# Weights decoded by a chain of seven in-place passes, in ten slots, with the attention part reordered

## The edit

The table is now computed in place in one strand of seven passes on one tile buffer: PReLU (int to float), a linear pass written as an integer, a linear pass on the same bits read as float, one on the bits as integer, one as float, two PReLUs, and then the weighing. Linear pass 2 is on ScalarE for odd tiles and on VectorE for even ones. There are ten such buffers and three for scales. ScalarE issues the scale loads, SyncE the code loads. Tile 0 is decoded in three pieces. In the attention part x is loaded first, the two batch rows are staggered, x is added by TensorE in PSUM, and several copies are split between VectorE and ScalarE.

```diff
...
+BEND1 = (0.125, -0.5203959345817566, 1.388720154762268)
+POWER2 = (10555756.0, 29379618.0)
+LOG3 = (0.7173372507095337, 1.3423804500027408e-38)
+POWER4 = (1.3260139226913452, -11932905.0)
+LOG5 = (8.257475852966309, -1.8798795567944632e-37)
+BEND6 = (2.980232594040899e-08, -1.5576887130737305, 0.9027972221374512)
+BEND7 = (1.9999966621398926, -0.4235730469226837, 0.4257930517196655)
+OFFSET = 0.22301249206066132
+UNIT = 1.5787800550460815
...
-    CODE_SLOTS, SCALE_SLOTS, Y_SLOTS, Z_SLOTS = 3, 2, 4, 3
+    SLOTS, SCALE_SLOTS = 10, 3
...
+    def pieces(k):
+        if k == 0:
+            return [(0, GU), (GU, 2 * GU), (2 * GU, COLS)]
+        return [(0, cols(k))]
+    def count(k, i=None):
+        return sum(len(pieces(j)) for j in range(k)) + (len(pieces(k)) if i is None else i + 1)
+    def power2_on_act(k):
+        return k % 2 == 1
...
-        code = [sb(f"code{s}", [P, COLS], I32) for s in range(CODE_SLOTS)]
+        w = [sb(f"w{s}", [P, COLS]) for s in range(SLOTS)]
         scale = [sb(f"scale{s}", [P, COLS]) for s in range(SCALE_SLOTS)]
-        ys = [sb(f"y{s}", [P, COLS]) for s in range(Y_SLOTS)]
-        zs = [sb(f"z{s}", [P, COLS]) for s in range(Z_SLOTS)]
...
+        def load_scales(engine, k):
+            src = scales[k] if k < FULL else half_scales
+            for i, (a, b) in enumerate(pieces(k)):
+                for h in range(2):
+                    engine.dma_start(scale[k % SCALE_SLOTS][h * BLOCK:(h + 1) * BLOCK, a:b],
+                                     src[h:h + 1, a:b].to_broadcast([BLOCK, b - a])).then_inc(
+                                         scale0_in[i] if k == 0 else scale_in[k % SCALE_SLOTS], 16)
...
+            for k in range(TILES):
+                if k >= SLOTS:
+                    sp.wait_ge(down_done, k - SLOTS + 1)
+                elif k >= ATT_SLOT:
+                    sp.wait_ge(kv_done, B)
+                    sp.wait_ge(rden_turned, B)
                 src = codes[k] if k < FULL else half_codes
...
-                    sp.wait_ge(z2_ready, k + 2 - CODE_SLOTS)
-                    load_codes(k + 1)
-                sp.wait_ge(w_ready, k - SCALE_SLOTS + 1)
-                load_scales(k)
...
+                for i, (a, b) in enumerate(pieces(k)):
+                    sp.dma_start(wt_int(k, i), src[:, a:b]).then_inc(code0_in[i] if k == 0 else code_in[k % SLOTS], 16)
             for m in range(B):
...
+                sp.wait_ge(y_ready, 2 * m + 1)
+                sp.dma_start(out[m][:, 0:WIDE], x1[m][:, 0:WIDE]).then_inc(y_stored, 16)
...
+            def bend1(k, i=0):
                 if k >= TILES:
                     return
...
+                if k == 0:
+                    act.wait_ge(code0_in[i], 16)
+                else:
+                    act.wait_ge(code_in[k % SLOTS], 16 * (k // SLOTS + 1 - (k % SLOTS == 0)))
+                a, b, slope = BEND1
+                nc.scalar.activation(wt(k, i), wt_int(k, i), ACT.Prelu, bias=b, scale=a, alpha=slope).then_inc(bend1_done, 1)
+            def power2(k, i=0):
+                if k >= TILES or not power2_on_act(k):
+                    return
+                act.wait_ge(bend1_done, count(k, i))
+                a, b = POWER2
+                nc.scalar.activation(wt_int(k, i), wt(k, i), ACT.Identity, bias=b, scale=a).then_inc(power2_act_done, 1)
+            def bend6(k, i=0):
                 if k >= TILES:
                     return
...
+                act.wait_ge(log5_done, count(k, i))
+                a, b, slope = BEND6
+                nc.scalar.activation(wt(k, i), wt_int(k, i), ACT.Prelu, bias=b, scale=a, alpha=slope).then_inc(bend6_done, 1)
+            def bend7(k, i=0):
+                if k >= TILES:
+                    return
+                act.wait_ge(bend6_done, count(k, i))
+                a, b, slope = BEND7
+                nc.scalar.activation(wt(k, i), wt(k, i), ACT.Prelu, bias=b, scale=a, alpha=slope).then_inc(bend7_done, 1)
...
+            def scales_in(k):
+                if k >= TILES:
+                    return
+                if k >= SCALE_SLOTS:
+                    act.wait_ge(w_ready, count(k - SCALE_SLOTS))
+                load_scales(nc.scalar, k)
...
+            exp_q(0)
             exp_k(0)
...
             copy_ctxT(0)
+            exp_q(1)
+            widen_b(0)
+            bend1(0, 0)
+            copy_expkT(0)
+            bend1(0, 1)
+            copy_ctxT(1)
             exp_k(1)
...
+            bend1(0, 2)
+            bend6(0, 0)
+            bend7(0, 0)
             copy_expkT(1)
...
-                make_z0(k + 1)
+            bend6(0, 1)
+            widen_b(1)
+            scales_in(0)
+            scales_in(1)
+            bend1(1)
+            scales_in(2)
+            power2(1)
+            bend7(0, 1)
+            bend6(0, 2)
+            bend7(0, 2)
+            normalise_b(0)
+            copy_x1(0)
+            bend1(2)
+            copy_xTa(0)
+            copy_xTa(1)
+            normalise_b(1)
+            bend6(1)
+            bend7(1)
+            bend1(3)
+            power2(3)
+            copy_x1(1)
+            silu_gate(0)
+            bend6(2)
+            bend7(2)
+            bend1(4)
+            scales_in(3)
+            bend6(3)
+            silu_gate(1)
+            bend7(3)
+            bend1(5)
+            scales_in(4)
+            scales_in(5)
+            power2(5)
+            for k in range(4, TILES):
                 silu_gate(k - 2)
-                make_y0(k + 1)
-                make_z3(k)
-                make_y1(k)
+                bend6(k)
+                bend7(k)
+                bend1(k + 2)
+                power2(k + 2)
+                scales_in(k + 2)
             silu_gate(TILES - 2)
             silu_gate(TILES - 1)
+            for m in range(B):
+                act.wait_ge(y_ready, 2 * m + 2)
+                act.dma_start(out[m][:, WIDE:N], x1[m][:, WIDE:N]).then_inc(y_stored, 16)
...
+            def power2(k, i=0):
+                if k >= TILES or power2_on_act(k):
+                    return
+                dve.wait_ge(bend1_done, count(k, i))
+                nc.vector.tensor_scalar(wt_int(k, i), wt(k, i), POWER2[0], POWER2[1], ALU.mult, ALU.add).then_inc(power2_dve_done, 1)
+            def log3(k, i=0):
                 if k >= TILES:
                     return
...
+                if power2_on_act(k):
+                    dve.wait_ge(power2_act_done, count_act(k, i))
+                else:
+                    dve.wait_ge(power2_dve_done, count_dve(k, i))
+                nc.vector.tensor_scalar(wt(k, i), wt(k, i), LOG3[0], LOG3[1], ALU.mult, ALU.add).then_inc(log3_done, 1)
+            def power4(k, i=0):
                 if k >= TILES:
                     return
...
+                dve.wait_ge(log3_done, count(k, i))
+                nc.vector.tensor_scalar(wt_int(k, i), wt_int(k, i), POWER4[0], POWER4[1], ALU.mult, ALU.add).then_inc(power4_done, 1)
+            def log5(k, i=0):
+                if k >= TILES:
+                    return
+                dve.wait_ge(power4_done, count(k, i))
+                nc.vector.tensor_scalar(wt(k, i), wt(k, i), LOG5[0], LOG5[1], ALU.mult, ALU.add).then_inc(log5_done, 1)
+            def weigh(k, i=0):
+                a, b = pieces(k)[i]
+                dve.wait_ge(bend7_done, count(k, i))
+                if k == 0:
+                    dve.wait_ge(scale0_in[i], 32)
+                else:
+                    dve.wait_ge(scale_in[k % SCALE_SLOTS], 32 * (k // SCALE_SLOTS + 1 - (k % SCALE_SLOTS == 0)))
+                nc.vector.scalar_tensor_tensor(wt(k, i), wt(k, i), OFFSET, scale[k % SCALE_SLOTS][:, a:b], ALU.add, ALU.mult).then_inc(w_ready, 1)
...
+            rden_q(0)
+            power2(0, 0)
+            log3(0, 0)
+            soft_q(0)
+            power2(0, 1)
             rsum_k(0)
...
+            power4(0, 0)
+            log5(0, 0)
+            log3(0, 1)
             rsum_k(1)
+            power4(0, 1)
+            mask_kv(0)
             rden_q(1)
...
+            log5(0, 1)
+            power2(0, 2)
+            log3(0, 2)
+            power4(0, 2)
+            log5(0, 2)
+            stats(1, 0)
             soft_q(1)
             mask_kv(1)
...
+            normalise_a(0)
             shift(1, 0)
...
+            weigh(0, 0)
+            log3(1)
+            power4(1)
+            stats(1, 1)
+            copy_xTb(0)
             shift(1, 1)
...
+            normalise_a(1)
+            log5(1)
+            weigh(0, 1)
+            power2(2)
+            copy_xTb(1)
+            weigh(0, 2)
+            log3(2)
+            power4(2)
+            weigh(1)
+            log5(2)
+            log3(3)
+            gated(0)
+            power4(3)
+            log5(3)
+            weigh(2)
+            power2(4)
+            log3(4)
+            power4(4)
+            gated(1)
+            weigh(3)
+            log5(4)
+            for k in range(4, TILES):
+                power2(k + 1)
+                log3(k + 1)
```

(177 more changed lines are left out.)

157 lines of the change are left out of this document (39 added, 118 removed).

## The computation

```python
x = x + xattn(layernorm(x), ctx, ctx)   # q = softmax(x over each 16 channels), k = softmax(ctx over N)
                                        # out = q @ (k^T v), per head; B, 128, 1024
h = layernorm(x)
Wg, Wu, Wd = (NF4[codes] * scales per block of 64)   # 2752 x 1024 each (Wd: 1024 x 2752), codes int32
x = x + (silu(h @ Wg.T) * (h @ Wu.T)) @ Wd.T
```

## The kernel as it stood

| | |
|---|---|
| median of 3 runs | 356.95 us (356.69 to 357.35) |
| span of the profiled execution | 355.8 us (the cores: 348.7 to 355.8 us) |
| busy: PE, DVE, ACT, POOL | 78%, 79%, 71%, 2% |
| mean granted clock of TensorE | 0.90 |
| moved by DMA | 71.48 MB, mean 201 GB/s |
| chain that ended last | PE 47%, DVE 21%, ACT 19%, issue 9%, DMA 2% |

### Its profile

One profiled execution on the slowest core, in us unless ns is written; L12 is line 12 of the kernel. 1 busy time (PEld: TensorE's weight loads), 2 busy tenths in 40 slices (PEclk: granted clock), 3 DMA queues, 4 the chain that ended last, 5 costly groups with the idle time before them and its releaser, 6 DMA issues.

```text
span 355.8 us, 2569 instructions; the slowest of 8 cores (348.7 to 355.8 us)
## 1 busy us (share of the span) xinstructions
PE 278.1 (78%) x1000; PEld 203.0 (57%) x1000; DVE 280.4 (79%) x142; ACT 253.9 (71%) x127; POOL 8.8 (2%) x25
## 2 busy tenths in 40 slices
PE   2897258099679869959949949949949949949996
PEld 1894146087367556646636736727727727728762
DVE  2508769995996997898899799699699699699603
ACT  1881589994993993993993993994995896796000
POOL 2130100000000000000000000000000000000000
PEclk9999558569969989989989989989989998998998
DMA  7999949288969959959959959959969959815003
GB/s 181 286 216 322 195 141 217 94 177 268 266 152 268 287 125 271 261 156 273 229 189 268 236 184 268 217 204 256 233 207 235 258 198 228 208 23 118 2 0 119
DMA packets 7853, 71.48 MB, mean 201 GB/s; under 512 B 1184, under 2 KB 1184, under 8 KB 2208
## 3 DMA queue, kind: packets, MB, share of 16 engines
q1 hardware_dynamic: 7840, 71.31, 74.9%
HBM read 70.25 MB, written 1.05 MB: 200 GB/s over the span
## 4 chain that ended last, share of the span: by engine, by line
PE 47%; DVE 21%; ACT 19%; issue 9%; DMA 2%; SPq 0%; POOL 0%; ACTq 0%; DVEq 0%
PE pair L550 28%; PE pair L560 13%; DVE y L392 9%; DVE y L399 9%; ACT z L249 9%; ACT y L249 8%; PE pair L462 3%; DMA cs<-in_ctx 2%; PE pair L479 2%; PE pair L489 2%; DVE z L385 1%; ACT xs L241 1%; DVE z L377 0%; DVE bn L335 0%; DVE x L367 0%
## 5 line engine op out<-in xcount | busy, mean ns | idle before, releaser
L550 PE MATMUL pair<-xT,y 128*128 128x256 f32 x688 | 175.4, 419 | 56.4 <-DVE y L399 56.4
L550 PEld LDWEIGHTS pair<-xT,y 128*128 128x128 f32 x688 | 144.4, 212 | 94.1 <-DVE y L399 68.8
L249 ACT ACTIVATE y<-z 128x3072 f32<-128x3072 f32 (+1 forms) x22 | 59.9, 2721 | 50.3 <-PE pair L560 50.2
L560 PE MATMUL pair<-y,inter 128*128 128x512 f32 (+1 forms) x176 | 79.1, 592 | 0.0
L392 DVE SCALAR_TENSOR_TENSOR y<-z,y 128x3072 f32<-128x3072 f32 (+1 forms) x22 | 72.7, 3306 | 2.7 <-ACT y L249 2.4
L385 DVE SCALAR_TENSOR_TENSOR z<-code,z 128x3072 f32<-128x3072 int32 (+1 forms) x22 | 72.8, 3310 | 0.8
L399 DVE SCALAR_TENSOR_TENSOR y<-y,scale 128x3072 f32<-128x3072 f32 (+1 forms) x22 | 72.8, 3309 | 0.8
L377 DVE TENSOR_SCALAR z<-z 128x3072 f32<-128x3072 f32 (+1 forms) x22 | 38.1, 1732 | 30.7 <-ACT y L249 30.7
L249 ACT ACTIVATE z<-z 128x3072 f32<-128x3072 f32 (+1 forms) x22 | 59.7, 2715 | 0.0
L249 ACT ACTIVATE z<-code 128x3072 f32<-128x3072 int32 (+1 forms) x22 | 59.7, 2715 | 0.0
L249 ACT ACTIVATE y<-y 128x3072 f32<-128x3072 f32 (+1 forms) x22 | 59.7, 2713 | 0.0
(11 more groups left out here) (44 smaller groups left out, 68.6 us busy)
## 6 DMA issues: line engine op xcount, KB each, us to landing
code<-in_codes SPq DMA_DIRECT2D x21, 1536.0 KB, 12.8
scale<-in_scales SPq DMA_DIRECT2D x42, 768.0 KB, 9.5
cs<-in_ctx SPq DMA_DIRECT2D x2, 512.0 KB, 6.7
xs<-in_x SPq DMA_DIRECT2D x2, 512.0 KB, 8.3
code<-in_half_codes SPq DMA_DIRECT2D x1, 1024.0 KB, 12.4
scale<-in_half_scales SPq DMA_DIRECT2D x2, 512.0 KB, 5.7
out_y<-x SPq DMA_DIRECT2D x4, 256.0 KB, 2.0
```

The source lines that it names most:

```text
L249: return nc.scalar.activation(dst, src, ACT.Prelu, bias=b, scale=a, alpha=slope)
L550: i = pe.matmul(pGU[k % 2][:, g, :], ys[k % Y_SLOTS][:, a:a + P], xT[:, t, :], start=(t == 0), stop=(t == HT - 1))
L560: i = pe.matmul(pOut[m][h], inter[k % 2][0:rows, m * C:(m + 1) * C], ys[k % Y_SLOTS][0:rows, a + h * WIDE:a + (h + 1) * WIDE], start=(k == ...
```

## Forecast, written ahead of the run

It took ScalarE, at 11.0 us a tile, to bound the new kernel, just ahead of TensorE: 357 - 43 (tiles 3 to 19) - 13 (earlier start) = 301 us, less 2 us for lookahead: 299 us, range 289 to 313 us.

## On the chip

Faster: a run takes 5.6% less time than it did.

The changed kernel takes 338.26 us (334.18 to 346.31, 5 runs) against 357.32 us of the kernel before on the same chip: 0.9444 of its time, 95% interval 0.9392 to 0.9496. That is 19 us less, a third of the 58 us forecast. In some executions the cores of one die show a lower granted clock and take longer; the ratios leave those out, here one of the five.

The account below looks back on a forecast made before the run.

Parts of the forecast that it names:

- The old limit: Kernel before: VectorE (some 12.1 us a tile) and its exchanges with ScalarE set a period of 13.7 us; TensorE needs 10.3 us.
- The passes: VectorE's new chain: 3.5 one-source passes of 1.73 us, one two-source pass of 3.31 us and gating, 9.8 us a tile.
- The period of the engines: New kernel, tiles 3 to 19: 11.0 us a tile, ScalarE largest, just ahead of TensorE; saves 43 us against 13.7 us.
- the 1.1 us: ScalarE's issue of the scale loads: up to 1.1 us a tile, counted within its 11.0 us.
- The transfers: All loads: about 267 us, 12 us a tile; ten slots let them start early, so they bind only weakly, near the end.
- The early gain: Before tile 3: shortened attention part and tile 0 weighed in pieces bring tile 3's weighing some 13 us earlier.
- The 2 us for a closer lookahead: Last term of the sum: the closer lookahead may take 2 us more off, from 301 to 299 us.
- The strongest way to slower: Integer-view passes, and in-place float ones, at 3.31 us: VectorE 15.3 us a tile, 383 us; called unlikely, chance of slower 0.04.

## Looking back

### Why the prediction was right in direction and wrong in size

The kernel became faster, as forecast, but by 19 us and not 58: 338.26 us against 299 us with a range of 289 to 313 us. The main cause of the missing gain is the transfers of the scales: without them the new kernel took 302.14 us.

- **The old limit: right about the transfers, incomplete about the engines.** The prediction said that VectorE and its exchanges with ScalarE set the pace, with 13.7 us a tile. That the transfers did not is shown: with the scale loads taken out of the old kernel it took 356.53 us beside 356.59 us. But ScalarE also stood idle for 50.2 us behind TensorE's down products, and TensorE was 47% of the chain that ended last, so TensorE was in the loop.
- **The passes: right.** It put three and a half short passes a tile and one long one on VectorE in place of one short and three long; VectorE's busy time fell from 280.4 to 230.4 us, and passes on integer views took 1.75 us on a full tile like the float ones. The Trainium skill (VectorE: DVE Perf Modes, What auto-detection actually checks) gives a faster mode to an instruction with a single source, if source and destination are in SBUF and their outermost lengths are both even or equal; the trace agrees, with 1.75 us for such passes and 3.36 us for the two-source one.
- **The period of the engines: close, too long.** It said 11.0 us, with ScalarE first. Without scale loads the new kernel ran at 10.1 us a tile with all three engines full. That run issued none, but with one scale load a tile in place of two it ran at 10.0 us on a core whose TensorE was granted the full clock, so the 1.1 us that the prediction gave to their issue did not show. Without that term its sum has TensorE first, at 10.3 us.
- **The transfers: the step that failed.** The prediction had them at "12 us a tile" and let them "bind only weakly, near the end", because ten slots let them start early. They were above its own 11.0 us already, the ten slots were for codes alone (scales had three), and the time of the sixteen engines for the same bytes grew from 267 to 291 us. So the tiles came 13.0 us apart from tile 3 to 13, at full DMA share, and VectorE stood idle for 67.3 us waiting for scales. Without scale loads the new kernel took 302.14 us, so 36 of the missing 39 us go with the scale loads. That this lies so near 299 us is in part luck: the engines' period came out 0.9 us a tile shorter than forecast (some 15 us over 16 tiles), and tile 3 was still weighed at 95.34 us, some 12 us later than forecast.
- **Why the transfers are that slow.** Scale loads write 64 partitions each and moved 214 GB/s alone, code loads write 128 and moved 353 GB/s. Storing distinct rows, still loaded in two halves, left the period at 13.4 us; loading them as one transfer over 128 partitions brought the DMA engines' time for the same bytes from 292 to 223 us and the time from 335.16 to 313.7 us (beside 374.5 us of the kernel before in both cases), with 283 us on the two cores whose TensorE was granted 1.00 from 102 to 150 us (0.81 on the others). That one load is also twice as large as each half was; no run tried size and partitions apart, but 512 KB loads over 128 partitions at the start of the kernel moved 283 GB/s, so size is hardly all of it. The Trainium skill (SBUF — State Buffer, Door 1: The DMA port swizzle) states that 64 partitions reach 8 of 16 ports, about 218 GB/s at best; the trace agrees, with 214 GB/s. The Trainium skill (DMA: Bandwidth & Descriptors, Specifications) puts HBM at some 358 GB/s for a core; the 353 GB/s of the codes are near that, though single slices of 2.45 us of that stretch show up to 421 GB/s.
- **The early gain: lost to the order of the loads and their rate.** It expected tile 3 some 13 us sooner; it came 3.3 us later, at 99.65 us. ScalarE began to issue scale loads at 23.3 us, while SyncE was queueing codes that were not needed until much later. With 7 weight and 6 scale slots, and the scales issued further ahead, tile 3 was weighed at 81.45 us, 15 us sooner than before the change, and the time was 329.2 us. But with the old slots and order and one scale load over 128 partitions tile 3 came at 75.94 us, so the faster loads mend it too. Most of the gain that the change did bring, 20.4 us, came between tiles 13 and 19, as the last codes came in. The 2 us for a closer lookahead rest on no row, and no run shows them.
- **The strongest way to slower** (integer views at the speed of two-source passes, 3.31 us) did not occur: those passes took 1.75 us.

### What to carry to other kernels

When a change speeds up the engines, put the transfers' time per tile beside the new period; if it is the larger, expect it to be the new period for as long as all streams run, since slots only move transfers in time: it was 13.0 us with 10 and 3 slots and 13.3 us with 7 and 6. Read each kind of load's rate by itself: the average of the kernel before (270 GB/s) hid one kind at 353 and one at 214 GB/s. And split slots between streams by what is waited for next: buffers for a stream that is not urgent take time of the DMA engines from the one that is (338.26 against 329.2 us here).

### What the runs showed of the hardware

- A load over 64 partitions moved 214 GB/s, over 128 partitions 353 GB/s, each by its share of the sixteen engines' time. That the read comes from one row or from 64 made next to no difference (291 and 292 us of the sixteen engines for the same bytes, period 13.0 and 13.4 us).
- The two kinds of load at once, from two queues, moved 235 to 247 GB/s at full share, less than in turns (270 GB/s); on one queue in close order 226 GB/s. The cause is open. With both kinds over 128 partitions the two queues at once moved 326 GB/s at full share (core 2, 102 to 150 us).
- TensorE's granted clock differed between cores in one run with the same work: from 102 to 150 us TensorE was busy all the time on both, and core 7 was granted 0.81 on average (between its levels of 1.2 and 2.4 GHz), core 2 1.00. The kernel bound by TensorE had spans of 311.2 and 283.1 us there. Why is not known.
